# Fifteen instead of ten weight chunks composed from rounded halves, with GpSimd weighting every narrow part

## The chip, the cores and the metric

The kernel runs on one core of one Trainium2 chip. The metric is device time in microseconds (us). A core has TensorE (PE, matmuls; its weight loads are shown as PEld), VectorE (DVE), ScalarE (ACT), GpSimd (POOL) and SyncE (SP), which here only issues DMAs. The engines run their own instruction lists and meet at semaphores.

## The reference

One transformer layer on 8 sequences of 256 tokens with 128 features, all in f32:

```python
qkv = x @ w_qkv.T + b_qkv                    # 16 heads of 8
scores = q @ k.T / sqrt(8) + sliding_mask    # |i - j| <= 8
x1 = layernorm(x + softmax(scores) @ v @ w_out.T + b_out)

w = softmax(top_k(logits, 32)); W1 = sum_k w[k] * A1[k] @ B1[k]   # 32 experts, rank 64
                                W2 = sum_k w[k] * A2[k] @ B2[k]
out = layernorm(x1 + gelu(x1 @ W1) @ W2)     # W1 is 128 x 512, W2 is 512 x 128
```

All 32 experts are taken (top 32 of 32), so each of W1 and W2 is one sum over 32 x 64 = 2048 rows.

## The kernel before

The work goes batch by batch (8 batches, one sequence each). The order on every engine is written out by hand; semaphores alone tie the engines together.

**Composing the weights.** The 4096 rows of the two sums are 32 chunks of 128 rows: chunks 0 to 15 make W1, 16 to 31 make W2 (transposed). A chunk sits in one of 16 places of the ring `parts` and has a narrow part (128 columns) and a wide part (512 columns). `compose` multiplies narrow by wide on PE into PSUM. There are two ways. A plain chunk is one f32 matmul (L400; the trace shows two instructions for one). GpSimd has first multiplied the narrow parts of its pair of chunks by their softmax weights, in place (`scale_pair`, L829). A split chunk is three matmuls in the type f32r (L392, L393, L394) on rounded halves: `round_chunk` on ScalarE rounds the wide part (L561), weights the narrow part into `narw` (L562) and rounds that (L565); `split_chunk` on GpSimd makes the two remainders (L836, L839). Before the change the split chunks are the ten chunks of the odd pairs from pair 7 on: 14, 15, 18, 19, 22, 23, 26, 27, 30 and 31. `HALVES` is the number of buffers for halves.

**The loop on PE** (L443 to L462), for b = 0 to 6: `scores(b+1)` (L341), `project_out(b-1)` (L369; later in the last two), one chunk, the first half of `attend(b)` (L358), one chunk, `turn_x1(b-2)` (L379), `values(b+1)` (L323), the second half of `attend(b)`, two chunks, `project(b+3)` (L312, L313; for b up to 4). From b = 1 on, loop b composes chunks 4(b+1) to 4(b+1)+3. `turn_x1(b)` transposes the normalised rows of a batch; it waits for three things:

```python
pe.wait_ge(x1T_split, b)
pe.wait_ge(qk_placed, (NQ + 1) * min(b + 5, B))
pe.wait_ge(x1_made, b + 1)
```

that is for the VectorE split of the batch before (the two share a PSUM bank), for ScalarE's `place_q` and `place_k` of batch b+4, whose inputs lie in that bank too, and for GpSimd's `normalise_z`.

**The loop on ScalarE** (L586 to L608), b = -1 to 6: `place_q(b+2)` (L534, four instructions; waits for the scores of batch b+1), exponentials of the first half of batch b+1 (L553; wait for VectorE's L671), `place_k(b+2)` (L540), `copy_x1T(b-2)` (L569), `round_chunk` of the first split chunk of group b+2 (chunks 4(b+2) to 4(b+2)+3), the second half of the exponentials, `round_chunk` of the rest, `place_v(b+1)` (L547).

**The loop on VectorE** (L753 to L774): row maxima and shift of the scores (L669, L671), the softmax transposes (L677), `normalise` (L690, L692, L699), `add_residual` (L708, L712), `moments` (L717), `split_x1T` (L722).

**The loop on GpSimd** (L871 to L881), b = 0 to 7: `bias_x(b+1)` (L845), `scale_pair` of the two pairs of group b+2 unless they are split pairs, `split_chunk` of the split chunks of group b+2, and `normalise_z(b-1)` (L853, L855, L856, L860), which ends with `x1_made`.

After the loops the feed-forward network runs in four groups of 512 tokens (`ff_in` L411 to L413, GELU L576, `ff_out` L418), with a second layer norm behind each. PE starts it with three `ff_in` ahead of the first half of `attend(7)`, which waits for `normalised` (L692) of batch 6.

Of the kernel before, what the change touches and what calls it, by code (L numbers as in the profile page):

```python
# [9 lines left out]
ACT = mybir.ActivationFunctionType  # L10
AX = mybir.AxisListType

P = 128
B, S, D = 8, 256, 128
# [13 lines left out]
CH = NP * R // P  # L28
PAIR = 2
RING = 16  # L30
UNDER_WAY = 3
PAIRS = 2 * CH // PAIR
# [9 lines left out]
FIRST_CHUNKS = 3  # L42


SPLIT_PAIRS = [i for i in range(7, PAIRS) if i % 2]
HALVES = 4


C_BQKV, C_QM, C_LG, C_END = 0, 3, 7, 7 + 2 * NP
# [3 lines left out]
def block_kernel(nc, x, xt, w_qk_t, small, v_masks, late, weights, out):  # L53
# [4 lines left out]
    with ExitStack() as ctx:  # L58
        def sb(name, shape, dt=F32):
            return ctx.enter_context(nc.sbuf_tensor(name, shape, dt))  # L60

        def sem(name):
            return ctx.enter_context(nc.semaphore(name))
# [44 lines left out]
        linv = sb("linv", [P, 2])  # L108
        wcol = sb("wcol", [P, 2 * CH])
        parts = sb("parts", [P, RING, D + F])  # L110
        narw = sb("narw", [P, HALVES, D])
        narh = sb("narh", [P, HALVES, D], F32R)
        narl = sb("narl", [P, HALVES, D], F32R)
        widh = sb("widh", [P, HALVES, F], F32R)
        widl = sb("widl", [P, HALVES, F], F32R)
        w1h = sb("w1h", [P, F], F32R)
# [63 lines left out]
        wcol_made = sem("wcol_made")  # L180
        nar_scaled = sem("nar_scaled")
# [27 lines left out]
        x1T_split = sem("x1T_split")  # L209

        wide_high = sem("wide_high")
        narrow_weighted = sem("narrow_weighted")
        narrow_high = sem("narrow_high")
        wide_low = sem("wide_low")
        narrow_low = sem("narrow_low")
        chunk_done = sem("chunk_done")
# [19 lines left out]

        def chunk_in(eng, c):
            eng.wait_ge(chunk_loaded[c % UNDER_WAY], 16 * (c // UNDER_WAY + 1))

        split = [c for i in SPLIT_PAIRS for c in range(i * PAIR, (i + 1) * PAIR)]  # L240

        @block.sync
        def _(sp):
# [49 lines left out]
        def _(pe):  # L293
# [88 lines left out]
            def compose(count):  # L382
                for c in range(done_chunks[0], done_chunks[0] + count):
                    start, stop = c % CH == 0, c % CH == CH - 1
                    if c == CH:
                        pe.wait_ge(w1_split, 1)
                    if c in split:
                        k = split.index(c)
                        n = k % HALVES
                        pe.wait_ge(wide_low, k + 1)  # L390
                        pe.wait_ge(narrow_low, k + 1)
                        pe.matmul(w_ps, narh[:, n, :], widh[:, n, :], start=start, stop=False, skip_group_check=True)  # L392
                        pe.matmul(w_ps, narh[:, n, :], widl[:, n, :], start=False, stop=False, skip_group_check=True)  # L393
                        mm = pe.matmul(w_ps, narl[:, n, :], widh[:, n, :], start=False, stop=stop,  # L394
                                       skip_group_check=True)
                    else:

                        i = c // PAIR
                        pe.wait_ge(nar_scaled, i + 1 - sum(p < i for p in SPLIT_PAIRS))
                        mm = pe.matmul(w_ps, parts[:, c % RING, 0:D], parts[:, c % RING, D:], start=start, stop=stop,  # L400
                                       skip_group_check=True)
                    mm.then_inc(chunk_done, 1)
                done_chunks[0] += count
# [29 lines left out]
            project(1)  # L433
            scores(0)
            compose(FIRST_CHUNKS - 1)
            project(2)
            compose(1)
            pe.wait_ge(late_loaded, 16)
            pe.wait_ge(qk_placed, 2 * (NQ + 1))
# [24 lines left out]
            b = B - 1  # L464
# [51 lines left out]
        def _(act):  # L516
# [5 lines left out]
            def place_q(b):  # L522
                act.wait_ge(qk_ready, 2 * b + 2 if b > 0 else 1)
                if b > 0:

                    act.wait_ge(scored, 2 * b)
                if b == 0:
                    for u in range(NQ):
                        act.activation(qx[:, 0:BLOCKS // 2, u, :], q0_ps[0].rearrange("p (m q) -> p m q", q=QB),
                                       ACT.Identity, bias=bqm[:, u:u + 1],  # L530
                                       scale=qm[:, u:u + 1]).then_inc(qk_placed, 1)
                    return
                for u in range(NQ):
                    act.activation(qx[:, :, u, :], q_ps(b).rearrange("p (m q) -> p m q", q=QB), ACT.Identity,  # L534
                                   bias=bqm[:, u:u + 1],
                                   scale=qm[:, u:u + 1]).then_inc(qk_placed, 1)

            def place_k(b):
                act.wait_ge(qk_ready, 2 * (b + 1))
                act.activation(kx[:, HALO:HALO + S], k_ps(b), ACT.Identity,  # L540
                               bias=bqkv[:, 1:2]).then_inc(qk_placed, 1)

            def place_v(b):
                act.wait_ge(v_turned, b + 1)
                for u in range(NQ):
                    r = slice(QB * u, QB * (u + 1))
                    act.activation(vx[r, b % 2, :, :, u, 0:HD], v_sb[r, :, :].rearrange("p m (j d) -> p m j d", j=NQ),  # L547
                                   ACT.Copy).then_inc(v_placed, 1)

            def exponentials(b, n):  # L550
                act.wait_ge(shifted, 2 * b + n + 1)
                p = pr[:, 2 * n:2 * n + 2, :, 0:KW].rearrange("p c m k -> p (c m) k")
                act.activation(p, p, ACT.Exp).then_inc(exp_done, 1)  # L553

            def round_chunk(k):
                c, n = split[k], k % HALVES
                chunk_in(act, c)
                act.wait_ge(wcol_made, 1)
                if k >= HALVES:
                    act.wait_ge(chunk_done, split[k - HALVES] + 1)  # L560
                act.activation(widh[:, n, :], parts[:, c % RING, D:], ACT.Copy).then_inc(wide_high, 1)  # L561
                act.activation(narw[:, n, :], parts[:, c % RING, 0:D], ACT.Identity,  # L562
                               scale=wcol[:, c:c + 1]).then_inc(narrow_weighted, 1)
                act.wait_ge(narrow_weighted, k + 1)
                act.activation(narh[:, n, :], narw[:, n, :], ACT.Copy).then_inc(narrow_high, 1)  # L565

            def copy_x1T(b):
                act.wait_ge(x1_turned, b + 1)
                act.activation(x1h[:, b * S:(b + 1) * S], xt_ps, ACT.Copy).then_inc(x1T_copied, 1)  # L569
# [16 lines left out]
            for b in range(-1, B - 1):  # L586

                if b + 2 < B:
                    place_q(b + 2)
                if b == -1:  # L590
                    place_k(1)
                exponentials(b + 1, 0)
                if 0 <= b < B - 2:
                    place_k(b + 2)
                if b >= 2:
                    copy_x1T(b - 2)

                halves = [k for k, c in enumerate(split) if c // 4 == b + 2]
                for k in halves[0:1]:
                    round_chunk(k)  # L600
                exponentials(b + 1, 1)
                for k in halves[1:]:
                    round_chunk(k)
                if b == 2:
                    act.wait_ge(chunk_done, CH)
                    act.activation(w1h[:, :], w_ps, ACT.Copy).then_inc(w1_copied, 1)
                if b >= 0:
                    place_v(b + 1)  # L608
# [203 lines left out]
        def _(pool):  # L812
# [18 lines left out]
                                   ALU.mult).then_inc(nar_scaled, 1)  # L831

            def split_chunk(k):
                c, n = split[k], k % HALVES
                pool.wait_ge(wide_high, k + 1)
                pool.tensor_tensor(widl[:, n, :], parts[:, c % RING, D:], widh[:, n, :],  # L836
                                   ALU.subtract).then_inc(wide_low, 1)
                pool.wait_ge(narrow_high, k + 1)
                pool.tensor_tensor(narl[:, n, :], narw[:, n, :], narh[:, n, :],  # L839
                                   ALU.subtract).then_inc(narrow_low, 1)  # L840

            def bias_x(b):
# [28 lines left out]
            for b in range(B):  # L871
                if b + 1 < B:
                    bias_x(b + 1)
                for i in (2 * b + 4, 2 * b + 5):
                    if i < PAIRS and i not in SPLIT_PAIRS:
                        scale_pair(i)
                for k, c in enumerate(split):
                    if c // 4 == b + 2:
                        split_chunk(k)
                if b >= 1:  # L880
                    normalise_z(b - 1)  # L881
# [12 lines left out]
            n = g % 2  # L894
# [64 lines left out]
```

## Time and profile before

| what | value |
|---|---|
| median of 3 runs | 115.15 us (115.07 to 115.34) |
| the profiled execution's own time | 115.67 us |
| its span, first to last instruction | 113.9 us |
| mean granted TensorE clock | 0.996 of full speed |
| busy share of PE, PEld, DVE, ACT, POOL | 94%, 70%, 78%, 63%, 49% |
| chain that ended last, by engine | PE 74%, DVE 18%, issue 3% |
| plain chunk matmuls (L400) | 44 instructions, 23.2 us busy |
| wide remainders on POOL (L836) | 10 instructions, 12.8 us busy, 14.7 us idle ahead of them until ACT's L561 |

The span is the part that the trace covers; 115.67 - 113.9 = 1.8 us lie outside it. A busy share is an average over a start, a middle of attention batches with chunks between them (about 8 to 81 us) and a feed-forward end, which have different limits. Each timeline row gives the start, the length, the engine, the line, what is written from what, the count, and in brackets how long the engine was idle ahead of it and for what.

### The profile page before, as it was taken

How to read it: one execution, taken by the hardware profiler on the slowest of the kernel's cores; microseconds unless marked ns; L12 is line 12 of the kernel's file. 1: busy time of each engine (PE TensorE's matmuls, PEld its weight loads, DVE VectorE, ACT ScalarE, POOL GpSimd, SP SyncE). 2: the span in 40 equal slices, each digit the busy share in tenths (PEclk: the TensorE clock that was granted, in tenths of full speed). 3: DMA queues.
4: the chain of work that ended last, by engine and by line, in shares of the span. 5: the costliest groups of instructions: out<-in, count | busy, mean ns of one | idle time of the engine just before them, and what ended most of it. 6: DMA issues, size and time to landing. Idle time of an engine off the chain costs nothing.

```text
span 113.9 us, 4578 instructions
## 1 busy us (share of the span) xinstructions
PE 107.4 (94%) x1930; PEld 80.2 (70%) x1930; DVE 89.0 (78%) x211; ACT 72.0 (63%) x148; POOL 56.3 (49%) x91
## 2 busy tenths in 40 slices
PE   5999999999999999999999999999899999999930
PEld 2677585576567589478657757768678989898920
DVE  4493999958996999999899799999747276537491
ACT  4178758807896899989879789647953180806200
POOL 8222154042579189659929927940633711301960
PEclk9999999999999999999999999999999999999998
DMA  1899998878988988920000000000000000220033
GB/s 58 267 312 366 311 268 304 261 217 262 321 244 277 287 257 263 300 93 9 0 6 0 6 0 6 0 6 6 0 6 0 3 0 24 74 75 17 0 92 92
DMA packets 10675, 14.48 MB, mean 127 GB/s; under 512 B 1056, under 2 KB 6560, under 8 KB 10656
## 3 DMA queue, kind: packets, MB, share of 16 engines
q1 hardware_dynamic: 10368, 13.88, 38.9%
q8 instruction: 15, 0.25, 0.9%
q10 hardware_dynamic: 288, 0.33, 0.8%
q14 instruction: 4, 0.03, 0.1%
HBM read 13.15 MB, written 1.05 MB: 125 GB/s over the span
## 4 chain that ended last, share of the span: by engine, by line
PE 74%; DVE 18%; issue 3%; POOLq 1%; POOL 0%
PE ps L400 13%; PE ps L341 11%; PE ps L418 9%; PE ps L358 8%; DVE top L669 5%; DVE pT L677 4%; PE ps L369 3%; PE ps L429 3%; PE ps L313 3%; PE ps L323 3%; PE ps L412 3%; PE ps L411 3%; PE ps L413 3%; DVE pr L671 2%; PE ps L312 2%
## 5 line engine op out<-in xcount | busy, mean ns | idle before, releaser
L400 PE MATMUL ps<-parts 128*128 128x512 f32 x44 | 23.2, 623 | 0.0
L836 POOL TENSOR_TENSOR widl<-parts,widh 128x512 fp32r<-128x512 f32 x10 | 12.8, 1282 | 14.7 <-ACT widh L561 14.7
L669 DVE TENSOR_REDUCE top<-ps 128x16 f32<-128x768 f32 x16 | 15.1, 945 | 5.5 <-PE ps L341 5.5
L677 DVE STREAM_TRANSPOSE pT<-pr 128x1024 f32<-128x1024 f32 x16 | 19.3, 1209 | 0.0
L534 ACT ACTIVATE qx<-ps,bqm,small_sb 128x256 f32<-128x256 f32 x28 | 13.5, 563 | 7.6 <-PE ps L341 7.5
L358 PEld LDWEIGHTS ps<-vx,pT 128*32 128x32 f32 x1024 | 12.1, 111 | 7.8 <-issue 7.6
L553 ACT ACTIVATE pr<-pr 128x768 f32<-128x768 f32 x16 | 13.5, 842 | 4.6 <-DVE pr L671 4.5
L671 DVE TENSOR_TENSOR pr<-ps,top 128x768 f32<-128x768 f32 x16 | 15.3, 958 | 0.5
L547 ACT ACTIVATE vx<-v_sb 32x288 f32<-32x288 f32 x32 | 14.7, 460 | 1.1 <-DVE v_sb L655 0.6
L341 PEld LDWEIGHTS ps<-kx,qx 32*128 32x128 f32 x512 | 15.4, 187 | 0.0
L341 PE MATMUL ps<-kx,qx 32*128 32x48 f32 x512 | 15.1, 266 | 0.0
L576 ACT ACTIVATE hT<-ps 128x512 f32<-128x512 f32 x16 | 9.0, 599 | 9.2 <-PE ps L413 7.2
L358 PE MATMUL ps<-vx,pT 128*32 128x36 f32 x1024 | 13.9, 202 | 0.3 <-DVE cx L692 0.3
L829 POOL TENSOR_TENSOR parts<-parts,wcol 128x256 f32<-128x256 f32 x11 | 6.7, 612 | 10.3 <-DMA parts<-in_weights 8.0
L886 POOL TENSOR_TENSOR rstd<-veps,halfc 128x4 f32<-128x4 f32 (+2 forms) x6 | 5.0, 835 | 13.0 <-DVE veps L726 13.0
L418 PE MATMUL ps<-w,hT 128*128 128x128 f32 x96 | 11.4, 275 | 0.0
L418 PEld LDWEIGHTS ps<-w,hT 128*128 128x128 f32 x96 | 11.1, 192 | 0.1
L400 PEld LDWEIGHTS ps<-parts 128*128 128x128 f32 x44 | 7.0, 189 | 2.6 <-issue 1.9
L845 POOL TENSOR_TENSOR xr<-xr,row_bias 128x256 f32<-128x256 f32 x8 | 5.8, 729 | 3.6 <-DVE row_bias L771 3.6
L569 ACT ACTIVATE x1h<-ps 128x256 fp32r<-128x256 f32 x8 | 3.1, 388 | 6.7 <-PE ps L379 6.7
L411 PE MATMUL ps<-x1h,w1h 128*128 128x512 f32 x16 | 6.7, 421 | 0.0
L412 PE MATMUL ps<-x1l,w1h 128*128 128x512 f32 x16 | 6.3, 396 | 0.0
(96 smaller groups left out, 187.2 us busy)
## 6 DMA issues: line engine op xcount, KB each, us to landing
parts<-in_weights SPq DMA_DIRECT2D x32, 320.0 KB, 4.0
xr<-in_x SPq DMA_DIRECT2D x8, 128.0 KB, 4.4
xT<-in_x_t SPq DMA_DIRECT2D x7, 128.0 KB, 4.0
out<-yo SPq DMA_DIRECT2D x3, 256.0 KB, 2.3
v_masks_sb<-in_v_masks SPq DMA_DIRECT2D x1, 200.0 KB, 3.6
late_sb<-in_late ACTq DMA_DIRECT2D x1, 192.0 KB, 3.5
xT<-in_x_t ACTq DMA_DIRECT2D x1, 128.0 KB, 3.4
wqkT<-in_w_qk_t SPq DMA_DIRECT2D x1, 128.0 KB, 3.2
```

The lines of the kernel that those rows point to most:

```text
L341: mm = pe.matmul(s_ps[:, j, m * KW:(m + 1) * KW], qx[r, m, :, :], kx[r, m * QB:m * QB + KW], start=False, stop=(m == BLOCKS - 1), skip_gro ...
L358: mm = pe.matmul(o, pT[:, b % 2, j, m, w, :], vx[:, b % 2, m + w, j, :, :], start=(w == 0), stop=(w == 1))
L400: mm = pe.matmul(w_ps, parts[:, c % RING, 0:D], parts[:, c % RING, D:], start=start, stop=stop, skip_group_check=True)
L411: pe.matmul(h_ps[i], w1h[:, f], x1h[:, tokens], start=True, stop=False)
L418: mm = pe.matmul(ff_ps[:, t * D:(t + 1) * D], hT[:, i, t * P:(t + 1) * P], w2[:, i, :], start=(i == 0 and t == 0), stop=(i == FI - 1), ski ...
L534: act.activation(qx[:, :, u, :], q_ps(b).rearrange("p (m q) -> p m q", q=QB), ACT.Identity, bias=bqm[:, u:u + 1], scale=qm[:, u:u + 1]).th ...
L547: act.activation(vx[r, b % 2, :, :, u, 0:HD], v_sb[r, :, :].rearrange("p m (j d) -> p m j d", j=NQ), ACT.Copy).then_inc(v_placed, 1)
L553: act.activation(p, p, ACT.Exp).then_inc(exp_done, 1)
L669: dve.tensor_reduce(t3, s4, AX.X, ALU.max).then_inc(max_found, 1)
L671: dve.tensor_tensor(pr[:, 2 * n:2 * n + 2, :, 0:KW], s4, t3.unsqueeze(3).broadcast_to([P, 2, BLOCKS, KW]), ALU.subtract).then_inc(shifted, 1)
L677: dve.transpose(pT[:, b % 2, 2 * n:2 * n + 2, :, :, :].rearrange("p c m w q -> p (c m w q)"), pr[:, 2 * n:2 * n + 2, :, :].rearrange("p c ...
L836: pool.tensor_tensor(widl[:, n, :], parts[:, c % RING, D:], widh[:, n, :], ALU.subtract).then_inc(wide_low, 1)
```

## The change

Three of the four chunks of a group are split from chunk 13 on: 13, 14, 15, 17, 18, 19 and so on to 29, 30, 31, fifteen in all. New are 13, 17, 21, 25 and 29; only chunks whose number is divisible by 4 stay plain from there. The buffers for halves go from four to six. GpSimd now weights the narrow parts of all 16 pairs in place, so `narw` goes, ScalarE no longer weights anything, and its rounding waits for `nar_scaled` of the chunk's pair.

```diff
-SPLIT_PAIRS = [i for i in range(7, PAIRS) if i % 2]
-HALVES = 4
+SPLIT = [c for c in range(13, 2 * CH) if c % 4]
+HALVES = 6
...
-                        pe.wait_ge(nar_scaled, i + 1 - sum(p < i for p in SPLIT_PAIRS))
+                        pe.wait_ge(nar_scaled, i + 1)
...
             def round_chunk(k):
-                c, n = split[k], k % HALVES
-                chunk_in(act, c)
-                act.wait_ge(wcol_made, 1)
+                c, n = SPLIT[k], k % HALVES
+
+                act.wait_ge(nar_scaled, c // PAIR + 1)
                 if k >= HALVES:
-                    act.wait_ge(chunk_done, split[k - HALVES] + 1)
+                    act.wait_ge(chunk_done, SPLIT[k - HALVES] + 1)
                 act.activation(widh[:, n, :], parts[:, c % RING, D:], ACT.Copy).then_inc(wide_high, 1)
-                act.activation(narw[:, n, :], parts[:, c % RING, 0:D], ACT.Identity,
-                               scale=wcol[:, c:c + 1]).then_inc(narrow_weighted, 1)
-                act.wait_ge(narrow_weighted, k + 1)
-                act.activation(narh[:, n, :], narw[:, n, :], ACT.Copy).then_inc(narrow_high, 1)
+                act.activation(narh[:, n, :], parts[:, c % RING, 0:D], ACT.Copy).then_inc(narrow_high, 1)
...
-                pool.tensor_tensor(narl[:, n, :], narw[:, n, :], narh[:, n, :],
+                pool.tensor_tensor(narl[:, n, :], parts[:, c % RING, 0:D], narh[:, n, :],
                                    ALU.subtract).then_inc(narrow_low, 1)
...
                 for i in (2 * b + 4, 2 * b + 5):
-                    if i < PAIRS and i not in SPLIT_PAIRS:
+                    if i < PAIRS:
                         scale_pair(i)
```

## Rows read from the trace of the kernel before

**Rows 1.** Busy time by engine (PE, PEld, DVE, ACT, POOL) from batch 4's scores to 5's
```profile
44.92:54.39 9.47, 9.47 (x221) 6.76 (x219) 8.81 (x17) 8.19 (x19) 6.72 (x11) 1.00 0.42 139
```
**Rows 2.** The chain that ended last: start, length, what
```profile
44.92 0.64 PE ps L369 x4
...
64.01 0.97 DVE top L669
...
80.86 0.43 DVE cx L692
```
**Rows 3.** Timeline of PE: two plain chunks and what follows, one split chunk
```profile
47.15 1.13 PE L400 MATMUL ps<-parts 128*128 128x512 f32 x2
48.26 0.41 PE L379 MATMUL ps<-late_sb,x 128*128 128x128 f32 x2
...
49.88 0.50 PE L392 MATMUL ps<-widh,narh 128*128 128x512 f32 x1
...
50.68 0.40 PE L392 MATMUL ps<-widh,narh 128*128 128x512 f32 x1
...
74.79 1.13 PE L400 MATMUL ps<-parts 128*128 128x512 f32 x2
...
75.76 0.38 PE L379 MATMUL ps<-late_sb,x 128*128 128x128 f32 x2
```
**Rows 4.** Timeline of ACT and PE ahead of the x1 transposes, loop 3
```profile
45.09 1.94 ACT L534 ACTIVATE qx<-ps,bqm,small_sb 128x256 f32<-128x256 f32 x4
46.95 0.84 ACT L553 ACTIVATE pr<-pr 128x768 f32<-128x768 f32 x1
47.70 0.46 ACT L540 ACTIVATE kx<-ps,small_sb 128x256 f32<-128x256 f32 x1
48.23 0.20 PEld L379 LDWEIGHTS ps<-late_sb,x 128*128 128x128 f32 x2 [0.78 <-issue]
48.50 0.65 PE L323 MATMUL ps<-xT,v_masks_sb 128*128 128x288 f32 x2
```
**Rows 5.** Timeline of ACT and DVE around a rounding, loop 5
```profile
68.03 0.62 ACT L561 ACTIVATE widh<-parts 128x512 fp32r<-128x512 f32 x1
69.19 0.83 ACT L553 ACTIVATE pr<-pr 128x768 f32<-128x768 f32 x1
70.55 1.21 DVE L677 STREAM_TRANSPOSE pT<-pr 128x1024 f32<-128x1024 f32 x1
```
**Rows 6.** Timeline of POOL, from the last group of split chunks to bias_x
```profile
68.73 1.29 POOL L836 TENSOR_TENSOR widl<-parts,widh 128x512 fp32r<-128x512 f32 x1 [2.45 <-ACT widh L561]
69.98 0.47 POOL L839 TENSOR_TENSOR narl<-narw,narh 128x128 fp32r<-128x128 f32 x1
...
71.85 0.46 POOL L839 TENSOR_TENSOR narl<-narw,narh 128x128 fp32r<-128x128 f32 x1
72.26 0.20 POOL L853 TENSOR_TENSOR rstd<-mv,epsc 128x2 f32<-128x2 f32 x1
...
73.98 0.61 POOL L860 TENSOR_TENSOR x<-x,rstd 128x256 f32<-128x256 f32 x1
74.55 0.73 POOL L845 TENSOR_TENSOR xr<-xr,row_bias 128x256 f32<-128x256 f32 x1
```
**Rows 7.** Timeline of PE at the first halves and second halves of attend(7)
```profile
80.72 0.40 PE L413 MATMUL ps<-x1h,w1l 128*128 128x512 f32 x1
81.43 0.85 PE L358 MATMUL ps<-vx,pT 128*32 128x36 f32 x64 [0.32 <-DVE cx L692]
...
83.92 0.39 PE L413 MATMUL ps<-x1h,w1l 128*128 128x512 f32 x1
84.24 0.87 PE L358 MATMUL ps<-vx,pT 128*32 128x36 f32 x64
```
**Rows 8.** Timeline of POOL and DVE: one overlapped pair, one transpose alone
```profile
70.62 1.27 POOL L836 TENSOR_TENSOR widl<-parts,widh 128x512 fp32r<-128x512 f32 x1 [0.17 <-ACT widh L561]
...
78.12 1.20 DVE L677 STREAM_TRANSPOSE pT<-pr 128x1024 f32<-128x1024 f32 x1
```

More of the change, by code:

```diff
@@ L110, in block_kernel @@
         parts = sb("parts", [P, RING, D + F])
-        narw = sb("narw", [P, HALVES, D])
         narh = sb("narh", [P, HALVES, D], F32R)
@@ L211, in block_kernel @@
         wide_high = sem("wide_high")
-        narrow_weighted = sem("narrow_weighted")
         narrow_high = sem("narrow_high")
@@ L238, in chunk_in @@
             eng.wait_ge(chunk_loaded[c % UNDER_WAY], 16 * (c // UNDER_WAY + 1))
-        split = [c for i in SPLIT_PAIRS for c in range(i * PAIR, (i + 1) * PAIR)]
         @block.sync
@@ L386, in compose @@
                         pe.wait_ge(w1_split, 1)
-                    if c in split:
-                        k = split.index(c)
+                    if c in SPLIT:
+                        k = SPLIT.index(c)
                         n = k % HALVES
@@ L596, in _ @@
                     copy_x1T(b - 2)
-                halves = [k for k, c in enumerate(split) if c // 4 == b + 2]
+                halves = [k for k, c in enumerate(SPLIT) if c // 4 == b + 2]
                 for k in halves[0:1]:
@@ L833, in split_chunk @@
             def split_chunk(k):
-                c, n = split[k], k % HALVES
+                c, n = SPLIT[k], k % HALVES
                 pool.wait_ge(wide_high, k + 1)
@@ L874, in _ @@
                 for i in (2 * b + 4, 2 * b + 5):
-                    if i < PAIRS and i not in SPLIT_PAIRS:
+                    if i < PAIRS:
                         scale_pair(i)
-                for k, c in enumerate(split):
+                for k, c in enumerate(SPLIT):
                     if c // 4 == b + 2:
```

## The prediction

> **What bounds the kernel now.** I read the page's shares first, then the chain that ended last, then the timelines of PE, ACT and POOL batch by batch, because all five new split chunks lie between 37 and 76 us. One batch of the middle takes 9.47 us and PE is marked busy for all of it, DVE for 8.81, ACT for 8.19, POOL for 6.72, at a granted clock of 1.00 [rows 1]. The chain runs on PE up to 64.01 us; there it passes to DVE and stays with it, without a gap worth the name, until L692 of batch 6 ends at 81.3 and lets PE start attend(7) [rows 2]. So PE time can be gained up to the scores that end at 64.0, and nothing that PE saves between 64 and 81 us comes through.
>
> "PE busy 9.47 of 9.47" hides a wait, though. The plain chunk ahead of turn_x1 starts at 47.15 and the transposes L379 at 48.26, 1.11 us later; in loop 6 the same two are 0.97 apart (74.79 to 75.76) [rows 3]. The difference is in the weight load: it starts at 48.23 after PEld has been idle for 0.78, and 48.23 is 0.07 after ACT's place_k ended (47.70 + 0.46 = 48.16) [rows 4]. The same holds in all four of loops 2 to 5, with 0.05 to 0.07 between the end of L540 and that load; in loop 6 there is no place_k. turn_x1 waits for qk_placed, so in loops 2 to 5 PE stands ready ahead of turn_x1 and waits for ScalarE. The true chain of a batch is: scores end (44.92 [rows 2]), place_q from 45.09, exponentials from 46.95, place_k to 48.16, the load at 48.23, values from 48.50 [rows 4], then attend's second half, two chunks, project, the next scores. The chunk in front of turn_x1 lies beside ScalarE's part of this chain.
>
> **What the change gives PE.** A split chunk takes 0.80 (49.88 to 50.68) where a plain one takes 0.97 when nothing holds what follows (74.79 to 75.76), both right behind attend [rows 3]: 0.17 less for each of 13, 17, 21, 25 and 29. All five are the chunk right ahead of turn_x1, in loops 2 to 6. In loops 2 to 5 (chunks 13, 17, 21, 25) the transposes still start when place_k is done: the 0.14 of hidden wait (1.11 - 0.97) becomes 0.31, and the gain is 0. Place_k doesn't move: it hangs on the scores' end over place_q and one exponential, and the change touches none of these. The transposes could start at most 0.03 sooner (48.26 against the load's 48.23), which in the three loops ahead of 64 us makes 0.09; I take 0, because values follows the load by 0.27 whether or not that 0.03 is there. In loop 6 (chunk 29) DVE holds the chain. If ScalarE's cover were gone, 3 x 0.17 = 0.51 would come through.
>
> **What it costs ScalarE.** A round takes 68.03 to 69.19 = 1.16 now [rows 5]. The weighting (0.39) goes, and I take 1.16 - 0.39 = 0.77; the group needs 3 x 0.77 = 2.31 instead of 2 x 1.16 = 2.32. The first round is 0.39 shorter, so the second exponentials start earlier, which nobody uses: they end at 70.02 and VectorE takes them at 70.55 [rows 5]. place_v ends where it did. A copy of the narrow part straight from the ring isn't in the trace; between a free one and one as long as the weighting, this is -0.3 to +0.1 a chunk, beside 0.5 us of cover: 0.
>
> **What it costs GpSimd, and the new wait.** One split is 1.25 (68.73 to 69.98) plus 0.41 (71.85 to 72.26), 1.66 [rows 6]. Three take 4.98, and ACT's halves are there in time after the first. normalise_z up to bias_x takes 72.26 to 74.55 = 2.29, bias_x 0.69 (0.73 less the 0.04 that neighbours overlap), a scale_pair 0.57 (a POOL instruction of 0.61 with its neighbour 0.57 later, as L860 and L845) [rows 6]. The batch is 4.98 + 2.29 + 0.69 + 2 x 0.57 = 9.10 where 6.7 were busy, against a period of 9.47 [rows 1]. It fits by 0.37. The new wait of ScalarE's round on nar_scaled: from the group's first remainder to the end of the next group's first scaling POOL needs 4.98 + 2.29 + 0.69 + 0.61 = 8.57; the next round starts 9.47 - 0.70 = 8.77 after that remainder (0.70 is 68.03 to 68.73 [rows 5, 6]). It is covered by 0.20. Queued behind that wait are the second exponentials and place_v; with their 0.5 us of slack at VectorE a lateness up to about 0.7 costs nothing there. The DMA waits that the second pair adds are over by then: by the times of SyncE's issues chunk 15, the latest of the first group, is in ahead of the first round. Six buffers for groups of three are the same two groups deep as four for two, so the wait on chunk_done stays past.
>
> What moves is x1_made, now behind three splits. In loops 2 to 5 it comes 1.3 to 1.7 later but still some 0.7 ahead of place_k's end. In loop 6 it doesn't: GpSimd starts the group of 29 to 31 at 68.73 as now, is through at 73.71, and ends L860 at 73.71 + 1.72 + 0.61 = 76.04 instead of 74.59 [rows 6]. PE's transposes of batch 4 want to start at 75.76 [rows 3]; with 0.06 for the semaphore and 0.03 behind the load it becomes 76.13, 0.37 later, and values 0.43 later, as its loads no longer hide. This lateness travels down PE to the L413 at 80.72, whose follower L358 comes 0.32 later when nothing holds it (83.92 to 84.24) [rows 7]: 80.72 + 0.37 to 0.43 + 0.32 = 81.41 to 81.47. Today it starts at 81.43, held by VectorE [rows 7]. So the cost is 0 to 0.04, and all of the cover is used up.
>
> **The sum.** Gain 0, cost 0.04: the span stays 113.9, the profiled time 115.7. The median of the runs is 0.52 below the profiled execution, and I carry the difference over: 115.15 + 0.04 = 115.2 us.
>
> The subtraction that reads the ring instead of narw has no row: the 0.47 of today's is one end, the 0.61 of a POOL instruction with twice the columns [rows 6] the other. I take 0.47, the same work; the other end makes x1_made of batch 4 later by 3 x 0.14 = 0.42, and with the cover gone the time 0.42 longer. A faster one gives nothing.
>
> GpSimd gets some 12 us more work (5 x (1.28 + 0.46 + 0.61)), beside VectorE's. The row: a softmax transpose that ran under a wide remainder took 1.21 (70.55 under 70.62) and one with GpSimd idle 1.20 (78.12) [rows 5, 8]. The Trainium skill, SBUF — State Buffer, in the section on SBUF's two separate sides, says that VectorE in a 2-port mode or with two SBUF inputs and GpSimd share one port pair, as "an exclusive lock, not a bandwidth split". If the rule held for these transposes, one would be blocked for up to a remainder; the trace shows nothing of this.
>
> **The rivals.**
> A: *PE's saving comes through.* For it: the chain names L400 for 1.06 us ahead of each L379. Against it: the load's start after place_k in four loops out of four. It gives 3 x 0.17 = 0.51, 114.6 us.
> B: *GpSimd becomes late for turn_x1(4)* and PE passes it on to attend(7), slower. Its place is x1_made of batch 4, its point 76.04 in the sum above: every further 0.1 us costs 0.1. For it: the cover is at zero, the scaling ahead of the round has only 0.20, and POOL's spans are rough. Against it: from 68.73 on the walk is made of GpSimd's own steps. With 0.1 more for each of three splits and 0.1 from the round's wait it is 0.4: 115.6 us.
> C: *A port conflict*: one transpose in the stretch where VectorE holds the chain is blocked by a wide remainder, 1.27 [rows 8]: 116.4 us. The equal 1.20 and 1.21 speak against it.
>
> **Chances.** Forecast 0.57, A 0.15, B 0.25, C 0.03. What can be told from no change here is 0.2%, 0.23 us. The forecast's own spread (115.0 to 115.4) gives a little to both sides, and part of B stays below 0.23: faster 0.17, same 0.56, slower 0.27. The range goes from A (114.6) to B with the dear subtraction (115.15 + 0.04 + 0.42, with a little for the runs: 115.7).
>
> **What would show it.** Right: L392 in front of turn_x1 in loops 2 to 6 and PEld idle longer ahead of L379, whose load still starts 0.05 to 0.07 after L540; the period of a batch still 9.47; L669 of batch 6 at 64.0; POOL busy about 9.1 of 9.47; in loop 6 L379 waiting for POOL's L860 at about 76.0; L358 of attend(7) at 81.4 to 81.5. Wrong: a shorter period (A), L561 idle until POOL's L829 by more than a tenth or L358 later than 81.5 (B), longer L677 (C).

## The result: 0.9% slower, through a wait that the prediction had not seen

The changed kernel takes 116.28 us (median of 15 runs) against 115.28 for the one before (15 runs beside them); the ratio is 1.0089 with a 95% interval of 1.0064 to 1.0113. The forecast was 115.2, range 114.6 to 115.7. A second measurement of the same kernel, among the experiments, gave 1.0050 (1.0019 to 1.0082). The two intervals overlap between 1.0064 and 1.0082, 0.7 to 0.9 us. The kernel before has itself moved from 115.15 to 115.28, so 0.13 us of the distance to the forecast is not the change's.

The profiled execution of the changed kernel is its fastest, 115.57 us with a span of 113.7, *shorter* than the 113.9 of before. So spans are compared stretch by stretch. The first lines of the profile page, busy time and the chain's engines, after:

```profile
span 113.7 us, 4612 instructions
...
PE 105.9 (93%) x1935; PEld 80.0 (70%) x1935; DVE 89.1 (78%) x211; ACT 71.6 (63%) x148; POOL 67.3 (59%) x106
...
PE 75%; DVE 9%; POOL 6%; issue 3%; ACT 3%; POOLq 1%; DVEq 0%; ACTq 0%
```

GpSimd has 11 us more work, near the 12 foreseen, and it and ScalarE are now in the chain. The first scores row of batch 6 on VectorE (the second mark of the table below), and the chain of waits after, in the last two attention batches (start, length, what), answers to [rows 2]:

```profile
63.10 0.96 DVE L662 TENSOR_REDUCE top<-ps 128x16 f32<-128x768 f32 x1 [0.51 <-PE ps L337]
```
```profile
67.12 0.63 ACT widh L557
...
67.82 1.30 POOL widl L829
...
73.76 0.60 POOL x L849
...
74.48 0.44 DVE z L701
...
80.66 0.43 DVE cx L685
...
81.23 0.85 PE ps L354 x48
```

Where VectorE alone held the chain before, it now leaves VectorE at L701 (`add_residual`, L708 before), goes to GpSimd's centring in `normalise_z` (L849, L856 before), back over all three splits, and to ScalarE's rounding. The times, from three marks that each kernel has (the first L669 of batch 3, that of batch 6, the start of attend(7)):

| kernel, profiled execution | L669 of batch 3 at | batch 3 to batch 6 | batch 6 to attend(7) |
|---|---|---|---|
| before | 35.50 | 28.51 | 17.42 |
| after | 34.66 | 28.44 | 18.13 |
| after, second measurement | 35.04 | 28.39 | 18.13 |

The middle is the same, as forecast. The stretch behind it is 0.71 us longer: 0.6% of the time. From the start of attend(7) to the end of the span both take 32.5 us (113.9 - 81.43 and 113.7 - 81.23). Ahead of batch 3 the changed kernel's execution was 0.84 us ahead, and already 1.16 at the second `project` (7.17 against 6.01), before anything that the change touches. The first matmuls on PE, before and then after:

```profile
4.58 1.06 PE L308 MATMUL ps<-xT,wqkT 128*128 128x128 f32 x4
5.43 1.06 PE L313 MATMUL ps<-xT,wqkT 128*128 128x256 f32 x2
```
```profile
4.58 0.68 PE L304 MATMUL ps<-xT,wqkT 128*128 128x128 f32 x4
5.09 0.60 PE L309 MATMUL ps<-xT,wqkT 128*128 128x256 f32 x2
```

The same four matmuls take 0.85 us to the next instruction in one and 0.51 in the other, at a granted clock of 1.00 in both. The second trace of the changed kernel has 0.85 too. Of the other experiments' traces all but two have 0.85 to 0.86; those two have 0.69 and 0.44.

**The wait itself.** VectorE and GpSimd after, timeline with the idle time and its cause in brackets:

```profile
72.95 0.96 DVE L664 TENSOR_TENSOR pr<-ps,top 128x768 f32<-128x768 f32 x1
74.48 0.42 DVE L701 TENSOR_TENSOR z<-ps,xr 128x256 f32<-128x256 f32 x1 [0.58 <-POOL x L849]
```
```profile
67.82 1.30 POOL L829 TENSOR_TENSOR widl<-parts,widh 128x512 fp32r<-128x512 f32 x1 [0.36 <-ACT widh L557]
...
72.36 0.46 POOL L832 TENSOR_TENSOR narl<-parts,narh 128x128 fp32r<-128x128 f32 x1
72.78 0.20 POOL L846 TENSOR_TENSOR rstd<-mv,epsc 128x2 f32<-128x2 f32 x1
...
73.73 0.62 POOL L849 TENSOR_TENSOR x<-z,mv 128x256 f32<-128x256 f32 x1
74.50 0.61 POOL L853 TENSOR_TENSOR x<-x,rstd 128x256 f32<-128x256 f32 x1
```

The tile `z` has one buffer. `add_residual(5)` on VectorE writes it, and GpSimd's centring of batch 4 reads it first; the code has `dve.wait_ge(x1_centred, b)` for this. The rows of before, GpSimd and VectorE, would have shown it:

```profile
73.22 0.61 POOL L856 TENSOR_TENSOR x<-z,mv 128x256 f32<-128x256 f32 x1
...
74.69 0.41 DVE L708 TENSOR_TENSOR z<-ps,xr 128x256 f32<-128x256 f32 x1
```

The centring ended at 73.83, 0.86 ahead of L708. The prediction moved GpSimd's end of the group from 72.26 to 73.71, 1.45 later: 75.28, so 0.59 behind 74.69. The trace has 0.58 of idle time there, and from L664's start to L701's 1.53 us against 0.87 before (73.82 to 74.69).

**What went as walked through.** The first instruction of the split chunk ahead of turn_x1 in loop 3, and what the transposes wait for (ACT, PEld and PE after; answers to [rows 3, 4]):

```profile
46.30 0.50 PE L388 MATMUL ps<-widh,narh 128*128 128x512 f32 x1
```
```profile
46.85 0.46 ACT L536 ACTIVATE kx<-ps,small_sb 128x256 f32<-128x256 f32 x1
47.38 0.20 PEld L375 LDWEIGHTS ps<-late_sb,x 128*128 128x128 f32 x2 [0.55 <-issue]
47.41 0.41 PE L375 MATMUL ps<-late_sb,x 128*128 128x128 f32 x2
```

The load starts 0.07 behind place_k's end (46.85 + 0.46 = 47.31) and the transposes 1.11 behind the chunk, exactly the distance of before, though a split chunk takes 0.80 where nothing holds what follows. PE's 0.17 is lost there. In loop 6, where the transposes wait for GpSimd instead, the distance is 1.36. One batch by engine, answer to [rows 1] (columns: stretch, its length, busy time of PE, PEld, DVE, ACT, POOL, granted clock, DMA share, GB/s):

```profile
44.00:53.49 9.49, 9.34 (x223) 6.94 (x219) 8.95 (x17) 8.12 (x18) 8.95 (x14) 1.00 0.40 132
```

A period of 9.49 against 9.47; PE's idle 0.15 shows now. GpSimd is at 8.95.

### The profile page after: what moved, and what is told of

Its sections match the earlier page's. It is cut to its first block, busy times and chain, and to the rows that moved or that the text cites. A ratio compares the mean times of both kernels' runs of the same rounds, so it can differ in the third digit from the quotient of the medians.

```text
span 113.7 us, 4612 instructions
## 1 busy us (share of the span) xinstructions
PE 105.9 (93%) x1935; PEld 80.0 (70%) x1935; DVE 89.1 (78%) x211; ACT 71.6 (63%) x148; POOL 67.3 (59%) x106
## 4 chain that ended last, share of the span: by engine, by line
PE 75%; DVE 9%; POOL 6%; issue 3%; ACT 3%; POOLq 1%; DVEq 0%; ACTq 0%
PE ps L396 13%; PE ps L337 11%; PE ps L414 9%; PE ps L354 8%; PE ps L365 3%; PE ps L425 3%; PE ps L388 3%; POOL widl L829 3%; PE ps L408 3%; PE ps L407 3%; PE ps L409 3%; PE ps L308 2%; PE ps L309 2%; PE ps L375 2%; PE ps L319 2%
## 5 line engine op out<-in xcount | busy, mean ns | idle before, releaser
L829 POOL TENSOR_TENSOR widl<-parts,widh 128x512 fp32r<-128x512 f32 x15 | 19.2, 1280 | 2.4 <-ACT widh L557 2.4
L662 DVE TENSOR_REDUCE top<-ps 128x16 f32<-128x768 f32 x16 | 15.1, 945 | 4.9 <-PE ps L337 4.9
L396 PE MATMUL ps<-parts 128*128 128x512 f32 x34 | 17.7, 620 | 0.0
L822 POOL TENSOR_TENSOR parts<-parts,wcol 128x256 f32<-128x256 f32 x16 | 9.7, 616 | 12.8 <-DMA parts<-in_weights 11.0
L664 DVE TENSOR_TENSOR pr<-ps,top 128x768 f32<-128x768 f32 x16 | 15.3, 958 | 0.5
L557 ACT ACTIVATE widh<-parts 128x512 fp32r<-128x512 f32 x15 | 9.3, 618 | 0.0
L396 PEld LDWEIGHTS ps<-parts 128*128 128x128 f32 x34 | 5.4, 189 | 2.6 <-issue 1.9
L388 PE MATMUL ps<-widh,narh 128*128 128x512 f32 x15 | 7.0, 465 | 0.0
```

The source lines that it names most:

```text
L662: dve.tensor_reduce(t3, s4, AX.X, ALU.max).then_inc(max_found, 1)
L664: dve.tensor_tensor(pr[:, 2 * n:2 * n + 2, :, 0:KW], s4, t3.unsqueeze(3).broadcast_to([P, 2, BLOCKS, KW]), ALU.subtract).then_inc(shifted, 1)
```

## The experiments

Three theories. **Z**: the loss is VectorE's wait for the centring of batch 4, because z has one buffer. **B**, the prediction's own slow rival: the loss is x1_made of batch 4 at PE's transposes, passed on to attend(7). **M**: it is spread over the middle. Beside them **K**, for the gain that failed to appear: PE waits for place_k. Ratios are to the kernel before, measured beside each. The marks of all kernels, from their traces:

| kernel | ratio (95% interval) | batch 3 to 6 | batch 6 to attend(7) |
|---|---|---|---|
| after without split chunk 29 | 0.9996 (0.9975 to 1.0017) | 28.44 | 17.47 |
| after, z and mv twice | 1.0041 (1.0009 to 1.0072) | 29.06 | 17.47 |
| after, norm ahead of third split | 1.0014 (0.9989 to 1.0038) | 29.02 | 17.43 |
| before's chunks, all weights on GpSimd | 1.0004 (0.9975 to 1.0033) | 28.38 | 17.43 |
| before, norm of batch 4 late | 1.0104 (1.0062 to 1.0146) | 28.51 | 18.35 |
| after again | 1.0050 (1.0019 to 1.0082) | 28.39 | 18.13 |
| before, place_k first | 0.9946 (0.9914 to 0.9978) | 27.96 | 17.43 |
| after, place_k first | 1.0043 (1.0010 to 1.0076) | 27.73 | 18.17 |
| the same, norm ahead of third split | 0.9954 (0.9923 to 0.9986) | 27.73 | 17.42 |
| the same, z and mv twice instead | 0.9964 (0.9931 to 0.9996) | 27.72 | 17.52 |
| place_k first, without split chunk 29 | 0.9975 (0.9943 to 1.0008) | 27.72 | 17.71 |
| place_k first, norm early, chunk ahead of project_out | 0.9949 (0.9916 to 0.9982) | 27.94 | 17.42 |

### Chunk 29 plain again

```diff
-SPLIT = [c for c in range(13, 2 * CH) if c % 4]
+SPLIT = [c for c in range(13, 2 * CH) if c % 4 and c != 29]
```

> The changed kernel with chunk 29 left a plain chunk, so that GpSimd splits two chunks and not three ahead of the normalisation of batch 4. Theory Z (the loss is VectorE's add_residual of batch 5 waiting for GpSimd's centring of batch 4, x1_centred, 0.58 us in the trace after): the centring comes 1.66 us earlier, the wait goes, the stretch from L662 of batch 6 to attend(7) is 17.4 us again instead of 18.1, and the time is some 0.65 us below the changed kernel's, ratio to before 1.002 to 1.004. Theory M (the loss is spread over the middle batches, from the busier GpSimd and ScalarE's new wait): the four middle groups are as in the changed kernel, ratio 1.007 or more. The prediction's rival B (PE's wait for x1_made of batch 4 passed on to attend(7)) also says that the loss goes here; the next run tells it from Z.

0.9996: all of the loss goes, below the expected 1.002, which lies just outside the interval. The stretch is 17.47 again, and L701 of loop 6 has no wait. M falls: four of the five new split chunks are still there and cost nothing.

### Two buffers for z

```diff
-                if b > 0:
-
-                    dve.wait_ge(x1_centred, b)
+                z = z2[:, b % 2, :, :]
+                if b > 1:
+
+                    dve.wait_ge(x1_centred, b - 1)
```

and the same two-buffer index for `mv` on VectorE and for both tiles in `normalise_z`.

> The changed kernel with two buffers for z and for mv, used in turn, so that add_residual of batch b waits for the centring of batch b-2 and not b-1; all 15 split chunks and the order on GpSimd stay. Theory Z: no wait at L701 in loop 6, 0.65 us faster than the changed kernel, ratio to before 1.002 to 1.004. Rival B: x1_made of batch 4 is as late as before, PE waits 0.4 us at the transposes of loop 6 and passes it on, so the loss stays: 1.007 to 1.009. Theory M: the same as B.

1.0041 lies a hair above Z's 1.004 and below B's 1.007, but its interval takes in both, and the 1.0050 of the changed kernel as well: the times don't tell Z from B here. The trace does. VectorE, then PE, with two buffers:

```profile
75.20 0.41 DVE L702 TENSOR_TENSOR z<-ps,xr 128x256 f32<-128x256 f32 x1
...
81.37 0.42 DVE L685 TENSOR_TENSOR cx<-ps,rden 128x256 f32<-128x256 f32 x1
```
```profile
76.67 0.41 PE L375 MATMUL ps<-late_sb,x 128*128 128x128 f32 x2 [0.40 <-POOL x L855]
...
81.99 0.87 PE L354 MATMUL ps<-vx,pT 128*32 128x36 f32 x64
```

GpSimd is as late as in the changed kernel and PE waits the same 0.40 at the transposes, but the stretch is 17.47. B's mechanism exists and costs 0.05 (17.47 against 17.42), about the prediction's 0 to 0.04: attend(7) starts 0.20 behind the end of VectorE's L685 (81.79) instead of 0.15 as before and after. (Without chunk 29 the stretch is 17.47 too, but there PE waits for L685 and most of the difference is an add_residual(4) that comes 0.03 later.) The 0.66 that goes is VectorE's wait. In this trace and the next the middle is 0.6 longer than elsewhere, in loop 2 alone, where PE stood inside attend for nothing that the profile shows. From PE's timeline with the normalisation early:

```profile
40.38 0.34 PE L354 MATMUL ps<-vx,pT 128*32 128x36 f32 x10 [0.38 <-issue]
```

No trace of the changed kernel has this gap; what decides on it isn't known. With it the times of these two kernels say less than their stretches.

### Normalisation ahead of the third split

```diff
+                        if c % 4 == 3 and b >= 1:
+                            normalise_z(b - 1)
                         split_chunk(k)
-                if b >= 1:
+                if b >= 1 and b + 2 > 7:
                     normalise_z(b - 1)
```

> The changed kernel with normalise_z(b-1) on GpSimd moved ahead of the third split chunk of its group. x1_centred and x1_made of each batch come 1.66 us earlier, the third chunk's halves 2.3 us later. Theory Z and rival B: both waits of loop 6 go, 0.65 us faster than the changed kernel, ratio to before 1.002 to 1.004. Theory M (GpSimd's load as such): it stays as loaded, 1.007 to 1.009.

1.0014 (the expected 1.002 to 1.004 lies mostly inside its interval), and 17.43 for the stretch with all fifteen split chunks in place and GpSimd's load unchanged. Order alone removes the wait and the loss in the stretch.

### GpSimd's weights alone

```diff
-SPLIT = [c for c in range(13, 2 * CH) if c % 4]
-HALVES = 6
+SPLIT = [c for c in range(13, 2 * CH) if c % 4 > 1]
+HALVES = 4
```

> The other part alone: GpSimd weights the narrow parts of all pairs and ScalarE rounds straight from the ring behind nar_scaled, but the split chunks are the ten of before (14, 15, 18, ...) with four buffers. Theory Z: GpSimd has only 0.57 us more in a batch, the centring is in time, ratio 0.998 to 1.002. Theory M (the new wait and the five weightings cost by themselves): 1.003 to 1.006.

1.0004. The wait on nar_scaled and the five additional weightings cost nothing that these runs resolve; the interval leaves room for 0.3%.

### The lateness alone, in the kernel before

```diff
                         split_chunk(k)
+                        if c == 2 * CH - 1:
+                            n = k % HALVES
+                            pool.tensor_tensor(spare[:, D:], parts[:, c % RING, D:], widh[:, n, :], ALU.subtract)
+                            pool.tensor_tensor(spare[:, 0:D], narw[:, n, :], narh[:, n, :], ALU.subtract)
```

> The kernel before with the two subtractions of chunk 31 done a second time into a spare tile, 1.66 us more on GpSimd ahead of the normalisation of batch 4 and nothing else. Theory Z: this lateness alone makes VectorE's z of loop 6 wait, 0.6 to 0.7 us, ratio 1.005 to 1.007. Rival B: VectorE doesn't wait, PE waits 0.4 us for x1_made at the transposes and passes on at most 0.05, ratio 1.000 to 1.001.

1.0104 is above Z's 1.007, whose range its interval (from 1.0062) still touches, and not B's 1.000. From its DVE and PE timelines:

```profile
75.95 0.42 DVE L709 TENSOR_TENSOR z<-ps,xr 128x256 f32<-128x256 f32 x1 [0.83 <-POOL x L857]
```
```profile
76.72 0.41 PE L380 MATMUL ps<-late_sb,x 128*128 128x128 f32 x2 [0.45 <-POOL x L861]
...
82.70 0.85 PE L359 MATMUL ps<-vx,pT 128*32 128x36 f32 x64 [0.59 <-DVE cx L693]
```

The wait is 0.83 and the stretch 0.93 longer (0.8%, inside the interval), more than in the changed kernel, because here GpSimd still waited 0.17 for ScalarE between the splits and started its second one 1.89 behind the first (69.07 to 70.96), in the changed kernel 1.67 (67.82 to 69.49). One late normalisation, made late by two additional subtractions on GpSimd and by no other edit, makes the kernel as slow as the change did.

### The changed kernel again

> The changed kernel once more, unaltered, beside the next three on one chip, for a second trace and a second ratio. Theory Z alone accounts for 0.7 us of the measured 1.0: ratio 1.005 to 1.007, and VectorE's z of loop 6 waits 0.5 to 0.7 us for GpSimd in this trace too. If something else costs 0.3 us, the ratio is again 1.008 to 1.010.

1.0050, the lower end of the expected, with the same 18.13 and the same wait:

```profile
74.81 0.42 DVE L701 TENSOR_TENSOR z<-ps,xr 128x256 f32<-128x256 f32 x1 [0.55 <-POOL x L849]
```

The first trace's 0.71 us is 1.0062 of 115.28: inside this interval, 0.0002 below the first. The 0.3 us by which the first median exceeds the trace isn't explained by anything in either trace, and this ratio doesn't repeat it.

### place_k first, in both kernels

```diff
-                exponentials(b + 1, 0)
                 if 0 <= b < B - 2:
                     place_k(b + 2)
+                exponentials(b + 1, 0)
```

> The kernel before, with one swap on ScalarE: place_k(b+2) ahead of the first exponentials of batch b+1 instead of behind them. Theory K (PE waits for place_k ahead of turn_x1 in loops 2 to 5, so what PE saves there is lost): the weight load of the transposes no longer starts 0.05 to 0.07 behind the kx instruction, L379 comes 0.97 behind the plain chunk instead of 1.06 to 1.11, three times 0.09 to 0.14 come through up to the scores that end at 64 us, ratio 0.996 to 0.997. Rival (the 1.06 is the chunk's own length): ratio 0.999 to 1.002 and L379 stays at 1.06 to 1.11.

0.9946, a little better than expected: the middle is 0.55 shorter, where three times 0.09 to 0.14 was priced. The kernel before, so ordered, loop 3 (PE, then ACT and PEld):

```profile
46.55 1.12 PE L400 MATMUL ps<-parts 128*128 128x512 f32 x2
47.51 0.38 PE L379 MATMUL ps<-late_sb,x 128*128 128x128 f32 x2
```
```profile
46.29 0.49 ACT L540 ACTIVATE kx<-ps,small_sb 128x256 f32<-128x256 f32 x1
47.08 0.14 PEld L379 LDWEIGHTS ps<-late_sb,x 128*128 128x128 f32 x1 [0.24 <-issue]
```

0.96 instead of 1.11, and the load runs under the chunk, 0.43 ahead of its matmul. K holds, and this swap by itself is worth 0.5%.

> The changed kernel with the same swap. Theory K: PE's saving of 0.17 a chunk now comes through with the hidden 0.14, 0.31 in each of three loops, so the middle takes 0.9 us less, batches of 9.16 where GpSimd needs 9.10. The wait for the centring of batch 4 stays or shrinks by 0.3. Ratio to before 0.997 to 1.002. If GpSimd can't follow at 9.16, x1_made becomes what turn_x1 waits for and the ratio is 1.003 or more. Rival (PE's saving doesn't exist): no better than the changed kernel, 1.009.

1.0043. In loops 2 to 5 the transposes now start 0.79 to 0.80 behind the split chunk, so PE's saving is real once place_k is out of its way (loop 3):

```profile
46.52 0.50 PE L388 MATMUL ps<-widh,narh 128*128 128x512 f32 x1
...
47.32 0.38 PE L375 MATMUL ps<-late_sb,x 128*128 128x128 f32 x2
```

The middle shrinks by 0.71 (28.44 to 27.73). The kernel before with the same swap has 27.96, so only 0.23 of it is the split chunks', where the prediction had 3 x 0.17 = 0.51 for it. The ratio is above 1.002, in the branch of the expectation in which GpSimd can't follow. VectorE in this kernel:

```profile
55.64 0.42 DVE L701 TENSOR_TENSOR z<-ps,xr 128x256 f32<-128x256 f32 x1 [0.22 <-POOL x L849]
...
64.94 0.42 DVE L701 TENSOR_TENSOR z<-ps,xr 128x256 f32<-128x256 f32 x1 [0.17 <-POOL x L849]
...
74.25 0.42 DVE L701 TENSOR_TENSOR z<-ps,xr 128x256 f32<-128x256 f32 x1 [0.39 <-POOL x L849]
```

GpSimd can't follow, but in loops 2 to 5 it doesn't show at turn_x1, as the expectation had it; it is z again, now in three loops (in loop 6 PE waits for x1_made too, 0.47). The last two of these waits lie in the stretch behind, which is 18.17, not shorter as hoped.

> The changed kernel with place_k first and with normalise_z ahead of the third split chunk. Theories K and Z together: 0.9 us less in the middle and no wait at VectorE's z in loop 6, ratio to before 0.991 to 0.994, faster than both kernels. If either is wrong, 0.998 or more.

0.9954: faster than both kernels, by less than expected. The stretch is 17.42, the middle 0.78 shorter than before's. The rest of the 0.9 stops at VectorE: from 37.84 to 53.41 us it works without a gap and the chain stays on it, with the split of W1 (L752 here, L759 before; 0.58) in between. The chain of this kernel:

```profile
52.50 0.43 DVE cx L685
...
52.96 0.46 DVE cT L692
53.41 0.14 issue
53.55 0.68 PE ps L365 x4
```

project_out waits for VectorE's cT.

> The changed kernel with place_k first and with two buffers for z and mv; GpSimd's order stays. Theories K and Z: VectorE doesn't wait, 0.9 us less in the middle, but turn_x1 of each loop follows three splits and the normalisation with little to spare at 9.16 a batch; ratio 0.994 to 0.998.

0.9964, as expected. PE's wait for x1_made at the transposes of loop 6 is 0.73 here (0.40 in the changed kernel) and 0.10 of it passes on (17.52).

> The changed kernel with place_k ahead of the exponentials and with chunk 29 plain. The centring of batch 4 is early enough as with the first of the experiments, PE's saving comes through in loops 2 to 4, and GpSimd's wait in loops 4 and 5 (0.2 us each, seen with place_k first) stays: ratio 0.995 to 0.998. Rival: those small waits hide behind VectorE's own slack, then 0.993 to 0.995.

0.9975, as expected; chunk 29 plain cures the last wait only, those of loops 4 and 5 (0.20 and 0.18) stay, and the second of them is in the 17.71.

> The changed kernel with place_k first, normalise_z ahead of the third split, and in loops 1 to 4 on PE one chunk ahead of project_out. In the trace without this last step PE waits for VectorE's cT (L692) ahead of project_out in loop 4 (0.14 us). Expectation: that wait goes and the rest stays, ratio 0.993 to 0.995. Rival: y comes 0.9 us later and VectorE's z now waits for it, 0.996 or more.

0.9949 is inside the expectation, but the middle is 27.94, not shorter than the 27.73 without the last step. The step brought nothing. It puts chunk 16, the first of W2, ahead of project_out in loop 3, and that chunk has to wait for VectorE's split of W1, whose PSUM bank it takes over:

```profile
45.04 1.12 PE L396 MATMUL ps<-parts 128*128 128x512 f32 x2 [0.48 <-DVE w1l L750]
```

By their intervals the kernel before with place_k first (0.9946), this one and the 0.9954 aren't told apart. Faster than both kernels they are, and the cheapest way there is the swap in the kernel before.

## Why the prediction was wrong

- **The chain of the kernel before: right.** PE to the scores of batch 6, then VectorE; and PE's hidden wait for place_k in loops 2 to 5. The swap experiment shows it.
- **The gain of 0: right.** Split 0.80 against 0.97, nothing comes through: 28.44 and 28.39 stand against 28.51, but the kernel with GpSimd's weights alone, which has none of the new split chunks, has 28.38.
- **ScalarE's cost of 0: right**, with a narrow copy of 0.30 and rounds of 0.72 (67.12 to 67.84), 0.05 shorter than taken. A subtraction from the ring takes what one from narw took, 0.46. What is new is that the round of chunk 29 stands in the chain, as it releases GpSimd's first remainder; that remainder starts 4.72 behind the batch 6 mark as before (63.10 to 67.82, 64.01 to 68.73), as forecast.
- **GpSimd's walk: right in its times.** GpSimd's normalisation of batch 4 starts 9.68 behind the batch 6 mark instead of 8.25 (63.10 to 72.78, 64.01 to 72.26), 1.43 later where 1.45 was worked out, and PE's transposes of loop 6 waited for it; with the other wait removed this costs 0.05, where 0 to 0.04 was said. The other end of the subtraction's price, 0.61 each and 0.42 in all, didn't come about.
- **"What moves is x1_made" is the step that failed.** normalise_z gives two signals that others wait for, x1_centred in its middle and x1_made at its end. The prediction followed only the second. The list of x1_centred's waiters has VectorE's add_residual of the next batch, which had 0.86 us of slack for a delay of 1.45, in the very stretch that the prediction had named as VectorE's without a gap. A wait there goes into the stretch whole: L701 comes 0.66 later and the stretch is 0.71 longer. The term was missing altogether: +0.6 to 0.7 us, where the sum had +0.04. Of the 1.00 us between the medians it leaves 0.3 open.
- **Rival B had the right engine and the wrong place.** It priced GpSimd's lateness from the point where PE feels it (76.04 against 75.76), and so called the cover "used up" where VectorE was already 0.6 us past its own. Its price of 0.4 needed slips that didn't happen; the real one needed none.
- **C didn't come about.** The transposes under a remainder take 1.20 to 1.21 after as before. The lock that the Trainium skill (SBUF — State Buffer, in the section on SBUF's two separate sides) states for VectorE in a 2-port mode or with two SBUF inputs doesn't show in these transposes, which read one tensor.
- **The range** ended at 115.7 on the ground of one uncertain duration. The error was one of the list of waits, and no bound on durations covers that.
- **The price of PE's saving**, 0.51 if ScalarE's cover were gone (rival A), was not borne out either: with place_k out of the way 0.23 came through, as VectorE then holds the chain.

## What to carry to other kernels

When work is added in front of a step, list every semaphore that the step gives, in its middle as well as at its end, and for each the instruction that waits and its slack; a tile with one buffer makes the reader's end such a signal for the next writer. Look at these slacks first on the engine that holds the chain. And where the busy time of the engine with the saving is 100%, check whether its weight loads start right behind another engine's instruction: such a wait doesn't show as idle and takes any saving made ahead of it.

## What was not expected of the hardware

Two executions of the same program don't start alike. The two traces of the changed kernel reach the first mark, L662 of batch 3, at 34.66 and 35.04 us, and 0.34 of these 0.38 lie in the first four matmuls behind the warm-up (0.51 against 0.85 us), with a granted clock of 1.00 in both. Over all traces of this case, in some of which edits act ahead of that mark, it lies between 34.66 and 35.84. So one profiled execution's span doesn't rank two kernels that differ by 0.7 us: here it ranked them the wrong way round.
